# The opening of a mixture-of-experts tower: chunk 1 routed one stage earlier, five chunks of taps gathered at once, an add ring of 8

**Profile.** The page is one execution under the profiler, slowest core; times in us unless marked ns, Lnnn a source line. Parts: engine busy times, 40 slices in busy tenths (PEclk is TensorE's granted clock), DMA queues, the critical chain, the costliest instruction groups (busy, mean ns, idle before and its releaser), DMA issues.

```text
span 698.8 us, 14116 instructions
## 1 busy us (share of the span) xinstructions
PE 547.8 (78%) x3373; PEld 468.6 (67%) x3373; DVE 336.6 (48%) x1242; ACT 356.8 (51%) x819; POOL 387.6 (55%) x328
## 2 busy tenths in 40 slices
PE   3654553659897988897999879888679999999950
PEld 3543442448786877786779769767558888888840
DVE  1278637464556446644755654553423333333313
ACT  2365352255556555756575665645325555555520
POOL 6200552706774777577667758767555555455540
PEclk9788566879999999999999999999879999999985
DMA  5990250213423333333323344335323333333339
GB/s 192 404 301 15 89 206 32 88 50 59 95 47 62 76 81 54 71 73 82 69 51 63 58 70 64 66 55 104 82 49 46 49 50 49 46 51 49 41 55 329
DMA packets 65259, 62.45 MB, mean 89 GB/s; under 512 B 9120, under 2 KB 54432, under 8 KB 65184
## 3 DMA queue, kind: packets, MB, share of 16 engines
q0 software_dynamic: 26736, 25.19, 22.2%
q1 hardware_dynamic: 37296, 34.27, 16.4%
q10 hardware_dynamic: 1152, 2.10, 0.8%
HBM read 33.92 MB, written 27.60 MB: 88 GB/s over the span
## 4 chain that ended last, share of the span: by engine, by line
PE 28%; POOL 24%; issue 19%; DMA 12%; DVE 9%; ACT 4%; SPq 3%; DVEq 1%; POOLq 0%; ACTq 0%
POOL sent L425 13%; POOL sums L439 8%; PE bank L1135 8%; DMA sums<-y,add_to 5%; PE bank L1107 4%; PE bank L1109 4%; PE bank L1108 4%; PE bank L1128 3%; POOL taps L416 3%; DMA sent<-rows,send_to 2%; DMA xs<-sent 2%; DMA taps<-embedding,ids_sb 1%; DMA w_raw<-sums 1%; DVE w_low L864 1%; PE bank L1103 1%
## 5 line engine op out<-in xcount | busy, mean ns | idle before, releaser
L439 POOL DMA_INDIRECT sums<-y,add_to x143 | 224.9, 1573 | 155.4 <-ACT y L590 135.9
L425 POOL DMA_INDIRECT sent<-rows,send_to x128 | 125.7, 982 | 120.4 <-DVE send_to L819 82.6
L880 DVE SCALAR_TENSOR_TENSOR hid<-hid,xs,bank 128x512 f32<-128x512 f32 x143 | 106.9, 748 | 118.0 <-PE bank L1109 96.1
L1135 PE MATMUL bank<-w_sb,hidT 128*128 x1144 | 153.6, 278 | 1.7 <-ACT hidT L576 1.7
L1107 PE MATMUL bank<-w_high,xsT 128*128 x286 | 130.0, 455 | 29.1 <-DVE xsT L869 29.1
L1135 PEld LDWEIGHTS bank<-w_sb,hidT 128*128 128x128 f32 x1144 | 140.5, 193 | 11.2 <-issue 3.2
L1109 PE MATMUL bank<-w_high,xsT 128*128 x286 | 116.1, 406 | 0.0
L1108 PE MATMUL bank<-w_low,xsT 128*128 x286 | 115.8, 405 | 0.0
L571 ACT ACTIVATE hid<-bank 128x512 f32<-128x512 f32 x143 | 85.5, 598 | 45.4 <-PE bank L1109 40.6
L576 ACT COPY hidT<-bank 128x512 f32<-128x512 f32 x143 | 83.9, 586 | 23.3 <-PE bank L1128 23.2
L590 ACT COPY y<-bank 128x128 f32<-128x128 f32 x143 | 37.7, 264 | 108.1 <-PE bank L1135 107.4
(11 more groups left out here) (165 smaller groups left out, 611.3 us busy)
## 6 DMA issues: line engine op xcount, KB each, us to landing
xs<-sent SPq DMA_DIRECT2D x143, 72.5 KB, 1.9
w_raw<-w SPq DMA_DIRECT2D x16, 512.0 KB, 10.2
w_sb<-w SPq DMA_DIRECT2D x8, 512.0 KB, 12.3
w_raw<-sums SPq DMA_DIRECT2D x16, 256.0 KB, 5.9
sums<-y,add_to POOLq DMA_INDIRECT x143
sums<-y SPq DMA_DIRECT2D x1, 2048.0 KB, 18.7
sums<-h SPq DMA_DIRECT2D x8, 256.0 KB, 2.4
sent<-rows,send_to POOLq DMA_INDIRECT x128
```

Source lines behind the costliest of these rows:

```text
L425: nc.gpsimd.indirect_dma_start(out=sent[:, :], out_offset=bass.IndirectOffsetOnAxis(ap=send_to_of[:, c % 2, s, t:t + 1], axis=0), in_=rows ...
L439: nc.gpsimd.indirect_dma_start(out=sums[t % 2][:, :], out_offset=bass.IndirectOffsetOnAxis(ap=add_to[:, t % RING:t % RING + 1], axis=0), i ...
L880: stt(hid[:, t % 2, :], hid[:, t % 2, :], xs[:, t % RING, bass.ds(column, 1)], up_banks[t % 2][:, :], ALU.mult, ALU.mult).then_inc(hid_rea ...
L1135: last = mm(y_bank[:, 0:D], hidT[:, m * P:(m + 1) * P], w2_sb[:, bass.ds(weights_at[t] + m * D, D)], start=(m == 0), stop=(m == HK - 1))
```

**Timings so far.**

| | us |
|---|---|
| median of 3 runs | 698.94 |
| lowest, highest | 697.96, 699.72 |
| profiled execution's own time | 700.5 |
| its span in the trace | 698.8 |
| busy: PE / PEld / DVE / ACT / POOL | 547.8 / 468.6 / 336.6 / 356.8 / 387.6 |

**Computes.**

```python
h = _L0_tok_ref(x, conv_w)                  # gather 3 taps per token, sum them
h = h + _L0_attn_ref(_layernorm(h), W_qk, W_v, b_v)
h = h + _L0_ffn_ref(_layernorm(h), Wr, br, Wgate, bgate, W1, W3, W2)
# _L0_ffn_ref: 4 groups x 4 experts; a token takes up to 2 groups and up to 2 experts in each
#   tw = softmax/top-2 weights of groups times softmax/top-2 weights of experts
#   for e in range(16):  out += tw[:, e] * ((silu(x @ W1[e]) * (x @ W3[e])) @ W2[e])
```

**Modification.** The opening gets a stage more (-4), and its stages take other chunks: a stage with `n` and `r` but no `a` (-2), and stages -1 and 0 that do without `n` and without `r`. Chunk 1 is thus routed in stage -1 (before: stage 0), beside the embedding of chunk 2; the program from stage 1 on is as before. The taps of chunks 2, 3 and 4 are gathered before the first stage (before: chunk 2's alone, and those of 3 and 4 among the sends); chunk 3's taps take the place of `hid` and `hidT`. The 32 splits are given to other steps, one a step, and VectorE's half comes a step later. The ring `add_to` has 8 slots; `y`, the ring of the results themselves, keeps 4. The rest of the diff lets TensorE wait for the buffers' readers in the new order.

```diff
-FIRST, LAST = -3, STAGES - 1
+FIRST, LAST = -4, STAGES - 1
+OPENING = {-4: (0, None, None), -3: (1, 0, None), -2: (None, 1, 0), -1: (2, None, 1), 0: (3, 2, None)}
...
-RINGED = 3
+RINGED = 4
+EARLY = 5
+ADDS = 8
...
+        taps_at.append(hid_space[:, :].rearrange("p (t n) -> p t n", t=TC))
...
-        add_to = sb("add_to", [P, RING], I32)
+        add_to = sb("add_to", [P, ADDS], I32)
...
+        def chunks_of(k):
+            return OPENING[k] if k in OPENING else (chunk(k + 3), chunk(k + 2), chunk(k + 1))
...
-        for _n in range(PIECES * SUBS):
-            _g = _n * 40 // (PIECES * SUBS)
-            split_at.setdefault((-2 + _g // STEPS, _g % STEPS), []).append((_n // SUBS, _n % SUBS))
+        for _k, _steps in ((-3, range(5, STEPS, 2)), (-2, range(11, STEPS, 2)), (-1, range(9, STEPS)),
+                           (0, range(STEPS))):
+            for _s in _steps:
+                split_at[_k, _s] = divmod(len(split_at), SUBS)
...
-                    if k == -1 and s == 12:
-                        sp.wait_ge(scores_done, nth(RINGED - 1, BC - 1))
+                    if k == -1 and s == 14:
+                        sp.wait_ge(scores_done, nth(2, BC - 1))
                         for p in range(EARLY_PIECES, PIECES):
                             load_weights(p)
...
-            for b in range(BC):
-                gather(2, b)
+            for c in range(2, EARLY):
+                for b in range(BC):
+                    gather(c, b)
             for k in range(FIRST, LAST + 1):
+                r, r_before = chunks_of(k)[2], chunks_of(k - 1)[2] if k > FIRST else None
                 for s in range(STEPS):
...
-                    if s < 4 and chunk(k) is not None:
+                    if s < 4 and r_before is not None:
                         for n in range(2):
-                            send(k, 8 + 2 * s + n)
-                    if s >= 8 and chunk(k + 1) is not None:
-                        send(k + 1, s - 8)
-                    if s in (12, 15) and k >= -1 and chunk(k + 4) is not None:
+                            send(r_before, 8 + 2 * s + n)
+                    if s >= 8 and r is not None:
+                        send(r, s - 8)
+                    if s in (12, 15) and k + 4 >= EARLY and chunk(k + 4) is not None:
                         gather(k + 4, (12, 15).index(s))
...
-                if t >= RING:
-                    dve.wait_ge(added[t % 2], added_by(t - RING))
-                nc.vector.tensor_copy(add_to[:, t % RING:t % RING + 1], xs[:, t % RING, REC - 1:])
+                if t >= ADDS:
+                    dve.wait_ge(added[t % 2], added_by(t - ADDS))
+                nc.vector.tensor_copy(add_to[:, t % ADDS:t % ADDS + 1], xs[:, t % RING, REC - 1:])
...
-                    for p, i in split_at.get((k, s), ()):
-                        split(p, i)
+                    if step_before(k, s) in split_at:
+                        split(*split_at[step_before(k, s)])
```

More of the change, by code:

```diff
@@ L118, in tower_kernel @@
         taps_ring = sb("taps", [P, TC, TAPS * D])
+        hid_space = sb("hid_space", [P, 3 * HID])
         taps_at = [taps_ring] + [within(f"taps{c}", (1 + c) * WEIGHTS + EARLY_FROM, [P, TC, TAPS * D])
-                                 for c in range(1, RINGED)] + [taps_ring] * (CHUNKS - RINGED)
+                                 for c in range(1, RINGED - 1)]
+        taps_at.append(hid_space[:, :].rearrange("p (t n) -> p t n", t=TC))
+        taps_at += [taps_ring] * (CHUNKS - RINGED)
         assert TC * TAPS * D <= WEIGHTS - EARLY_FROM
@@ L198, in tower_kernel @@
         xsT = sb("xsT", [P, 2, 2, P], F32R)
-        hid = sb("hid", [P, 2, HID])
-        hidT = sb("hidT", [P, HID])
+        hid = hid_space[:, 0:2 * HID].rearrange("p (r n) -> p r n", r=2)
+        hidT = hid_space[:, 2 * HID:]
         y = sb("y", [P, RING, D])
         zeros = y[:, :, :].rearrange("p r n -> p (r n)")
-        add_to = sb("add_to", [P, RING], I32)
+        add_to = sb("add_to", [P, ADDS], I32)
         ids_in = sem("ids_in")
@@ L213, in tower_kernel @@
         constants_ready = sem("constants_ready")
-        gathered_early = [[sem(f"gathered{c}_{b}") for b in range(BC)] for c in range(RINGED)]
+        gathered_early = [[sem(f"gathered{c}_{b}") for b in range(BC)] for c in range(EARLY)]
         gathered_late = [sem(f"gathered_late{b}") for b in range(BC)]
@@ L314, in tower_kernel, with step_before @@
         split_at = {}
-        for _n in range(PIECES * SUBS):
-            _g = _n * 40 // (PIECES * SUBS)
-            split_at.setdefault((-2 + _g // STEPS, _g % STEPS), []).append((_n // SUBS, _n % SUBS))
+        for _k, _steps in ((-3, range(5, STEPS, 2)), (-2, range(11, STEPS, 2)), (-1, range(9, STEPS)),
+                           (0, range(STEPS))):
+            for _s in _steps:
+                split_at[_k, _s] = divmod(len(split_at), SUBS)
+        assert len(split_at) == PIECES * SUBS
+        def step_before(k, s):
+            return (k, s - 1) if s else (k - 1, STEPS - 1)
         block = ctx.enter_context(nc.Block())
@@ L379, in _ @@
                         load_rows(t + RING)
-                    if s == 6 and chunk(k + 2) is not None:
-                        store_h1(k + 2)
-                    if k == -1 and s == 12:
-                        sp.wait_ge(scores_done, nth(RINGED - 1, BC - 1))
+                    n = chunks_of(k)[1]
+                    if s == 6 and n is not None:
+                        store_h1(n)
+                    if k == -1 and s == 14:
+                        sp.wait_ge(scores_done, nth(2, BC - 1))
                         for p in range(EARLY_PIECES, PIECES):
@@ L418, in gather @@
                         in_offset=bass.IndirectOffsetOnAxis(ap=ids_sb[:, c * TC + t:c * TC + t + 1], axis=0)
-                    ).then_inc(gathered_early[c][b] if c < RINGED else gathered_late[b], 16)
+                    ).then_inc(gathered_early[c][b] if c < EARLY else gathered_late[b], 16)
             def send(c, n):
@@ L439, in add @@
                 nc.gpsimd.indirect_dma_start(
-                    out=sums[t % 2][:, :], out_offset=bass.IndirectOffsetOnAxis(ap=add_to[:, t % RING:t % RING + 1], axis=0),
+                    out=sums[t % 2][:, :], out_offset=bass.IndirectOffsetOnAxis(ap=add_to[:, t % ADDS:t % ADDS + 1], axis=0),
                     in_=y[:, t % RING, :], in_offset=None, compute_op=ALU.add).then_inc(added[t % 2], 16)
@@ L607, in _ @@
             for k in range(FIRST, LAST + 1):
-                a, n, r = chunk(k + 3), chunk(k + 2), chunk(k + 1)
+                a, n, r = chunks_of(k)
                 for s in range(STEPS):
@@ L639, in _ @@
                         copy_qT(a, 1)
-                    for p, i in split_at.get((k, s), ()):
-                        split(p, i)
+                    if (k, s) in split_at:
+                        split(*split_at[k, s])
                     tile_end(t)
@@ L960, in _, with beside @@
             mm = nc.tensor.matmul
+            def beside(c):
+                return c + 1 < CHUNKS and c != 1
             def embed(c, b):
@@ L964, in embed @@
                     pe.wait_ge(shifts_ready, 1)
-                pe.wait_ge(gathered_early[c][b] if c < RINGED else gathered_late[b],
-                           32 if c < RINGED else 32 * (c - RINGED + 1))
+                pe.wait_ge(gathered_early[c][b] if c < EARLY else gathered_late[b],
+                           32 if c < EARLY else 32 * (c - EARLY + 1))
                 if c >= 1:
@@ L970, in embed @@
                         pe.wait_ge(max_ready, nth(c - 1, BC - 1))
+                        if c == 2:
+                            pe.wait_ge(places_taken, 1)
                     else:
@@ L973, in embed @@
                         if c >= 2:
-                            pe.wait_ge(shifted_ready, c - 1)
+                            pe.wait_ge(shifted_ready, 2 if c == 2 else c - 1)
                 to, taps = (front0, front1)[b], taps_at[c]
@@ L987, in transpose_probs @@
                 pe.wait_ge(probs_ready, nth(c, b))
-                if c + 1 < CHUNKS:
+                if beside(c):
                     pe.wait_ge(h_ready, nth(c + 1, b))
@@ L1010, in count_places @@
                 pe.wait_ge(chosen_ready, c + 1)
-                if c + 1 < CHUNKS:
+                if c == 1:
+                    pe.wait_ge(h_ready, nth(2, 0))
+                elif c + 1 < CHUNKS:
                     pe.wait_ge(h1_ready, nth(c + 1, 0))
@@ L1033, in transpose_xn @@
                     pe.wait_ge(max_ready, nth(c, 0))
-                elif c >= 2:
+                elif c == 2:
+                    pe.wait_ge(places_taken, 2)
+                elif c in (1, 3):
+                    pe.wait_ge(h1_ready, nth(c - 1, 0))
+                elif c >= 4:
                     pe.wait_ge(places_taken, c - 1)
-                elif c == 1:
-                    pe.wait_ge(h1_ready, nth(0, 0))
                 else:
@@ L1049, in project @@
```

(6 more changed lines are left out.)

**Forecast.** GpSimd's queue was taken to set the opening's pace up to the first expert product. The opening's 15 us and the add ring's 5 us summed to 20 us, giving 679 us, range 668 to 689.

**Effect.** The kernel now needs 2.7% less time.

The changed kernel took 679.98 us (median; 678.10 to 682.28), the kernel before 699.33 us beside it: ratio 0.9726, 95% interval 0.9686 to 0.9767. The forecast was 679 us. In a later measurement the same pair gave 677.96 and 702.06 us, ratio 0.9666 (0.9640 to 0.9691).

What follows compares the result with a forecast made beforehand.

Steps and rivals of the forecast that it cites:

- The opening: Up to the first expert product at 147.3 us: that product was to come at 132 us, 15 us earlier.
- The ring: Add ring of 8: removes VectorE's wait for the add of four tiles before, which delays xsT; taken as 5 us.
- The four terms from 53.6 us on: Estimates to the first product: stage -2 18 us, stage -1 25, stage 0 23, first five steps of stage 1 12.
- Chunk 1's sends were indeed done long before: Before the first product, put at 132 us: chunk 1's rows were to have long landed by then.
- the stages' own latency ended last: At the first product: the stages' latency, not chunk 1's rows, ends last; the extra stage gives back part of the gain.
- GpSimd's queue sets the pace of the opening: Before the change, twice: gathers among chunk 0's sends, then chunk 1's sends and row load, 31 us to the first product.
- running the latter beside stage 0's attention: Chunk 1's sends, begun at 116.2 us before the change, were to run beside that attention with no gathers among them.
- 95.8 us for the earliest start of chunk 3's embedding: Kernel before: chunk 3's gathers among chunk 0's sends were said to keep its embedding from starting before 95.8 us.
- The mechanism named: On VectorE, xsT stands behind the wait for adds; TensorE lost only 29.1 us waiting for xsT; 5 us taken.
- The way to the other side: Late weight pieces and 16 splits in stage 0 hold the first product to 150 us: 702 us; slower given 0.03.

**Why the prediction was right, and where its reasons were not.**

**Main cause.** The first expert product came 18 us earlier. Two parts of the change suffice for that: the taps of chunks 3 and 4 no longer come to GpSimd's queue among the sends, and the splits of the late weights no longer stand on ScalarE ahead of the copy of chunk 3's embedding. The early gathers alone brought the first product from 147.3 to 136.3 us, the late splits with them to 127.7 us. With these two and the add ring of 8, and the stages in their old order, the kernel took 678.5 us, as long as the whole change on that chip (678.0 us; before, 702.1 us). The new order of the stages is thus not needed for the gain. The opening is 18 us of the gain and the ring about 5, which is 23 us in sum; the first comparison had 19.4 us and the later one 24.1. That the forecast of 679 us lies within 1 us of the first comparison is thus in part luck.

**The opening, forecast at 15 us earlier, was 18.** The first product moved from 147.3 to 129.4 us. The four terms from 53.6 us on (stages -2, -1 and 0, and the first steps of stage 1) were 18, 25, 23 and 12 us. By the starts of the embeddings (71.8, 93.5, 119.0 us) and the first product they measured 18.2, 21.7, 25.5 and 10.4 us. They add up to 75.8, and 78 had been taken; the misses of 3.3 us one way and 2.5 us the other cancel in part. Chunk 1's sends were indeed done long before (all issued by 111 us), and the stages' own latency ended last, as said.

**What its reasons had wrong: one wait was seen where there were two, and the new order was not needed.** The prediction said that GpSimd's queue sets the pace of the opening, by the gathers among chunk 0's sends and by chunk 1's sends, and that running the latter beside stage 0's attention takes them off the path. In the changed kernel that is so: from the second half of chunk 3's embedding to the first product it took 32.4 us, against 51.5 before. But the order was not needed: the early gathers and the late splits do as much in the old one. With the early gathers alone the first product came at 136.3 us, 11 us earlier than before, and ScalarE then stood 6.4 us at a split whose weights landed at 87.9 us. The kernel before had the same wait of 6.8 us, hidden under the gather's; the prediction has no such term. The new order and the new splits with the old gathers gained only 4 us in the opening (143.3 us), since chunk 3's gathers then stood behind 21 sends and TensorE waited 11.7 us for them. Moving the late splits and the gathers, with the old order, gave 127.7 us.

The prediction also took 95.8 us for the earliest start of chunk 3's embedding. That is its second half; the first half started at 87.7 us. In the changed kernel the halves start at 93.5 and 96.9 us, so none of the gain lies ahead of them.

A gather's row on GpSimd says little of when its data is there: in the kernel before the last gather of chunk 3 held GpSimd for 0.97 us from 89.39 us on, and its taps came 6.37 us after that start, at 95.76 us. The Trainium skill, Perfetto Trace Analysis, section "DMA Instruction — SWDGE (GPSIMD)", says that such a row ends when the descriptors are written and not when the data has moved; by that rule, the trace agrees (0.97 against 6.37 us).

**The ring, forecast at 5 us, holds.** Alone it gave 5.1 us (ratio 0.9928, 0.9898 to 0.9957). Undone in the changed kernel, the ratio to the kernel before was 0.977, and the whole change had 0.9726 and 0.9666 in its two comparisons; the difference is 0.4 to 1.0%, and the two kernels were not timed side by side. The mechanism named is there: VectorE's wait for the add held up the xsT behind it. With the ring of 8 as the only change TensorE's waits for xsT fell from 29.1 to 21.3 us in all, but its waits for the rows of the next tile rose from 16.2 to 19.8 us, a term that the prediction did not have; the two together fell by 4.2 us. From the last chunk's routing to the last product this kernel took 197.9 us, against 205.1. In the stretch before it, from the first product on, it took 317.9 us, against 315.5, and in every profile with the ring of 8 this stretch was the longer one (317.9 to 323.0 us, against 315.5 to 317.8); why is left open.

**The way to the other side** (late weights and splits hold the first product to 150 us) did not come about: in the changed kernel ScalarE waits for no weights before the first product.

**What to carry to other kernels.**

Where a long wait is to be removed, look at what each in-order engine waits for in the same stretch: a second wait can lie wholly under the first, and part of the gain goes to it (here 6.4 us). Before a schedule is reordered, try the reorder's side conditions alone (here gathers and splits); they may be all of it. And don't read a change of half a per cent from two single profiles: here two such profiles showed nothing of a gain of 5 us.

**What the runs showed that was not expected.**

The changed kernel's time from the first product to the last differed by 3.2 us between two profiles from two measurements (520.0 and 516.8 us), more than half of what the ring is worth. The kernel with the ring alone spread from 693.65 to 702.83 us over ten runs, the kernel before beside it from 701.01 to 706.50 over thirteen.
